# Folding tiles onto 128 columns on TensorE and adding two of four tiles on VectorE in the last layer of a graph network

**Profile.** One profiled execution on the slowest core, in us unless ns is written; L12 is line 12 of the kernel. 1 busy time (PEld: TensorE's weight loads), 2 busy tenths in 40 slices (PEclk: granted clock), 3 DMA queues, 4 the chain that ended last, 5 costly groups with the idle time before them and its releaser, 6 DMA issues. The chain is left out here.

```text
span 31098.7 us, 504773 instructions
## 1 busy us (share of the span) xinstructions
PE 23947.7 (77%) x109314; PEld 18480.6 (59%) x109315; DVE 24179.3 (78%) x32356; ACT 18212.9 (59%) x66913; POOL 18895.2 (61%) x21358
## 2 busy tenths in 40 slices
PE   0000004887667888989989999999999999999999
PEld 0000002443223774444458888888888888888888
DVE  7700004887888666666679999999999999999999
ACT  0000001554333653333359989988998998998998
POOL 0777773776664006777756656666665665665665
PEclk9999998556999779999989999999999999999999
DMA  2111116885111006777779999999999999998999
GB/s 90 31 29 32 29 29 208 257 258 142 25 25 22 19 15 230 260 250 259 260 247 356 356 333 356 356 346 341 356 356 331 356 356 332 356 356 326 356 356 326
DMA packets 2649695, 7252.58 MB, mean 233 GB/s; under 512 B 1572986, under 2 KB 2063642, under 8 KB 2227516
## 3 DMA queue, kind: packets, MB, share of 16 engines
q1 hardware_dynamic: 1845260, 6330.76, 55.4%
q0 software_dynamic: 694720, 730.46, 10.2%
q10 hardware_dynamic: 109680, 190.99, 1.6%
HBM read 6103.15 MB, written 1147.36 MB: 233 GB/s over the span
## 5 line engine op out<-in xcount | busy, mean ns | idle before, releaser
L1719 POOL DMA_INDIRECT e_got<-round_table,e_index x9696 | 9181.4, 947 | 5331.9 <-ACT e_weight L1769 2605.1
L1890 DVE TENSOR_TENSOR e_weight<-e_weight,e_wide 128x2048 f32<-128x2048 f32 x7272 | 9710.8, 1390 | 183.9 <-DMA e_weight<-edge_weights 100.4
L1820 PE MATMUL e_node<-e_weight,e_hot 128*128 128x256 f32 x38784 | 9012.7, 386 | 115.1 <-DVE e_weight L1890 115.1
L1769 ACT ACTIVATE e_weight<-e_weight,e_got 128x32 f32<-128x32 f32 x38784 | 8453.1, 306 | 129.8 <-DMA e_weight<-edge_weights 129.8
L1820 PEld LDWEIGHTS e_node<-e_weight,e_hot 128*128 128x128 f32 x38784 | 7216.1, 191 | 1007.1 <-issue 117.7
L1820 PE MATMUL e_wide<-e_weight,e_hot 128*128 128x256 f32 x19392 | 4580.9, 379 | 0.0
L1820 PEld LDWEIGHTS e_wide<-e_weight,e_hot 128*128 128x128 f32 x19392 | 3684.5, 190 | 501.0
L752 POOL DMA_INDIRECT g_got<-second_table,g_index x3232 | 3066.2, 949 | 933.1 <-issue 749.6
L695 PE MATMUL t_turned<-ident,t_group 128*32 128x128 f32 x49 | 11.7, 417 | 4141.9 <-POOL t_group L686 4141.9
L1546 PE MATMUL g_weight_ps<-w,g_hidden 128*128 128x512 f32 x6464 | 3032.3, 613 | 175.2 <-DVE g_weight L1587 158.3
L777 ACT ACTIVATE e_hot<-iota,neglo 128x128 f32<-128x128 f32 x9696 | 3062.4, 386 | 13.6 <-DVE e_state L1950 13.6
(11 more groups left out here) (302 smaller groups left out, 30905.6 us busy)
## 6 DMA issues: line engine op xcount, KB each, us to landing
e_weight<-edge_weights SPq DMA_DIRECT2D x2424, 2048.0 KB
edge_weights<-g_weight SPq DMA_DIRECT2D x808, 1024.0 KB
e_got<-round_table,e_index POOLq DMA_INDIRECT x9696
edge_hidden<-h_hidden ACTq DMA_DIRECT2D x404, 256.0 KB, 4.0
g_hidden<-edge_hidden SPq DMA_DIRECT2D x808, 128.0 KB
g_got<-second_table,g_index POOLq DMA_INDIRECT x3232
s_rows<-edge_attr SPq DMA_DIRECT2D x284, 176.0 KB, 2.8
edges_by_src<-pad ACTq DMA_DIRECT2D x16, 2020.0 KB, 34.9
```

Of the source, the lines that this page charges most:

```text
L1719: g_.indirect_dma_start(got[q][:, u, :], None, k.round_table, bass.IndirectOffsetOnAxis(ap=index[q // 2][:, at:at + 1], axis=0)).then_inc( ...
L1769: half = a_.activation(w, w, ACT.Copy, scale=got[q][:, V - 1, f:f + 1])
L1820: last = t_.matmul(into, hot[q][:, u, :], weight[q][:, u, m * FOLD:(m + 1) * FOLD], start=m == 0, stop=m == 3)
L1890: v.tensor_tensor(w, w, x, ALU.mult).then_inc(done, 1)
```

**Timings so far.**

- time, median of 3 (range): 31118.01 us (31101.3 to 31140.88)
- profiled execution, its own time: 31100.47 us
- span of the profile: 31098.7 us
- TensorE, VectorE, ScalarE, GpSimd busy over the span: 77%, 78%, 59%, 61%
- chain that ended last: fold matmuls (L1820): 27% into e_node, 13% into e_wide
- chain that ended last: node-sum matmuls (L1842): 6%
- VectorE scale, 2048 / 1024 / 512 columns (from 12000 us on): 2277 / 1214 / 680 ns mean
- VectorE reduction of the fourth tile, 1024 columns: 1208 ns mean
- VectorE fold of 256 columns: 424 ns mean

**Computes.**

```python
w_e = (eh @ en2_w.T + en2_b).reshape(-1, D, D)      # once, one 32x32 matrix for each edge
for _ in range(STEPS):                              # STEPS = 6, D = 32
    msg = jnp.einsum('ei,eio->eo', out[src], w_e)
    agg = jax.ops.segment_sum(msg, dst, num_segments=n_nodes) + conv_bias
    m = jax.nn.relu(agg)
    h = _gru_cell(m, h, gru_wih, gru_whh, gru_bih, gru_bhh)
    out = h
```

**Change tried.**

- TensorE's fold slices are 128 columns wide and not 256: a tile takes eight matmuls of 128 columns in place of four of 256. The three folded tiles lie side by side in one bank of PSUM.
- VectorE folds all three with one reduction of 384 columns, in place of one of 512 and one of 256.
- VectorE's two scales of 2048 and 512 columns become one of 2560; ScalarE takes the other half of the third tile.
- Tiles 0 and 1 are added into a new node-sum array in SBUF by VectorE, one chunk later than before, at offsets that VectorE now reads from the table. TensorE adds up only tiles 2 and 3. Once per step VectorE adds the two arrays of sums.

```diff
--- before.py
+++ after.py
@@ -1647,9 +1647,10 @@
     chunks = k.TURNS * Q
     W = 2 * D
     WIDE = D * D
-    FOLD = 256
+    FOLD = 128
     V = U - 1
     HALF = D // 2
+    ADDED = 2
     with ExitStack() as ctx:
         sb = lambda n, sh, d=F32: ctx.enter_context(nc.sbuf_tensor(n, sh, d))
         sem = semaphores(k, ctx)
@@ -1664,15 +1665,16 @@
         fresh = [sb(f"e_fresh{h}", [P, G, D]) for h in range(2)]
         apart = [sb(f"e_apart{h}", [P, G, D]) for h in range(2)]
         conv_wide = sb("e_conv_wide", [P, 512 // D, D])
+        near_sums = sb("e_near_sums", [P, k.NB, D])
         node_ps, wide_ps = (ctx.enter_context(nc.psum_tensor(f"e_{n}", [P, 1024], F32)) for n in ("node", "wide"))
         sums = ctx.enter_context(nc.psum_tensor("e_sums", [P, 2048], F32))
         landed, base = k.landed_last, 0
         loaded = [sem(f"e_loaded{q}") for q in range(Q)]
         copied, started = sem("e_copied"), sem("e_started")
-        near, made, scaled_a, scaled_v, scaled_b, msg_made, free = (
-            sem(f"e_{n}") for n in ("near", "made", "scaled_a", "scaled_v", "scaled_b", "msg_made", "free"))
-        spread_x, halved, reached_a, reached, folded_a, folded_c = (
-            sem(f"e_{n}") for n in ("spread_x", "halved", "reached_a", "reached", "folded_a", "folded_c"))
+        near, made, scaled_a, scaled_b, msg_made, free = (
+            sem(f"e_{n}") for n in ("near", "made", "scaled_a", "scaled_b", "msg_made", "free"))
+        spread_x, halved, reached, folded, summed = (
+            sem(f"e_{n}") for n in ("spread_x", "halved", "reached", "folded", "summed"))
         t_stored = sem("et_stored")
         r_ready, r_turned, r_flat, r_done, r_squashed, r_fresh, r_tanh, r_next, r_steps = (
             sem(f"er_{n}") for n in ("ready", "turned", "flat", "done", "squashed", "fresh", "tanh", "next", "steps"))
@@ -1764,7 +1766,7 @@
                     act.wait_ge(scaled_b, n + Q)
                     a_.activation(x_ps, got[q][:, :, :].rearrange("p u i -> p (u i)"), ACT.Copy).then_inc(spread_x, 1)
                     act.wait_ge(loaded[q], (r * k.TURNS + i) * 16 + 16)
-                    for f in range(HALF):
+                    for f in range(HALF, D):
                         w = weight[q][:, V - 1, f * D:(f + 1) * D]
                         half = a_.activation(w, w, ACT.Copy, scale=got[q][:, V - 1, f:f + 1])
                     half.then_inc(halved, 1)
@@ -1815,30 +1817,28 @@
 
                 n = r * chunks + i * Q + q
 
-                def fold_in(u, into):
-                    for m in range(4):
-                        last = t_.matmul(into, hot[q][:, u, :], weight[q][:, u, m * FOLD:(m + 1) * FOLD], start=m == 0, stop=m == 3)
+                def fold_in(u):
+                    into = node_ps[:, q % 2 * 512 + u * FOLD:q % 2 * 512 + (u + 1) * FOLD]
+                    for m in range(WIDE // FOLD):
+                        last = t_.matmul(into, hot[q][:, u, :], weight[q][:, u, m * FOLD:(m + 1) * FOLD],
+                                         start=m == 0, stop=m == WIDE // FOLD - 1)
                     return last
 
                 pe.wait_ge(made, n + 1)
-                pe.wait_ge(folded_a, n + 1)
+                pe.wait_ge(folded, n + 1)
                 pe.wait_ge(scaled_a, n + 1)
                 for u in range(2):
-                    last = fold_in(u, node_ps[:, q % 2 * 512 + u * FOLD:q % 2 * 512 + (u + 1) * FOLD])
-                last.then_inc(reached_a, 1)
-                pe.wait_ge(folded_c, n + 1)
-                pe.wait_ge(scaled_v, n + 1)
+                    fold_in(u)
                 pe.wait_ge(halved, n + (Q + 1))
-                fold_in(2, wide_ps[:, 0:FOLD]).then_inc(reached, 1)
+                fold_in(2).then_inc(reached, 1)
 
             def add_up(r, i, q):
 
                 n = r * chunks + i * Q + q
                 at = blocks_of(k, pe, s, i * Q + q)
-                pe.wait_ge(folded_a, n + 3)
-                pe.wait_ge(folded_c, n + 2)
+                pe.wait_ge(folded, n + 3)
                 pe.wait_ge(msg_made, n + (Q + 1))
-                for u in range(U):
+                for u in range(ADDED, U):
                     last = t_.matmul(sums[:, bass.ds(at[u] * D, D)], k.ident[:, :] if u < V else hot[q][:, u, :], msg[q][:, u, :],
                                      start=False, stop=True, skip_group_check=True)
                 last.then_inc(free, 1)
@@ -1889,38 +1889,45 @@
             def scale(w, x, done):
                 v.tensor_tensor(w, w, x, ALU.mult).then_inc(done, 1)
 
-            def fold(q, u, n, columns, done):
-                v.tensor_reduce(msg[q][:, u:u + n, :], columns.rearrange("p (u i o) -> p u o i", u=n, o=D), AXX, ALU.add).then_inc(done, 1)
-
-            def fold_c(r, i, q):
+            def fold(r, i, q):
 
                 dve.wait_ge(reached, r * chunks + i * Q + (q + Q + 1))
-                fold(q, 2, 1, wide_ps[:, 0:FOLD], folded_c)
-
-            def fold_a(r, i, q):
-
-                dve.wait_ge(reached_a, r * chunks + i * Q + (q + 1))
-                fold(q, 0, 2, node_ps[:, q % 2 * 512:(q % 2 + 1) * 512], folded_a)
+                v.tensor_reduce(msg[q][:, 0:V, :], node_ps[:, q % 2 * 512:q % 2 * 512 + V * FOLD].rearrange("p (u i o) -> p u o i", u=V, o=D),
+                                AXX, ALU.add).then_inc(folded, 1)
+
+            def add(r, i, q, at, u):
+
+                n = r * chunks + i * Q + q
+                dve.wait_ge(folded, n + 3)
+                dve.wait_ge(summed, n * ADDED + (r + (u + 1)))
+                to = near_sums[:, bass.ds(at[u], 1), :].rearrange("p a f -> p (a f)")
+                v.tensor_tensor(to, to, msg[q][:, u, :], ALU.add).then_inc(summed, 1)
+
+            def ago(r, i, q, n):
+
+                return (r, i, q - n) if q >= n else (r, i - 1, q - n + Q)
 
             def turn(r, i, opening=False):
                 for q in range(Q):
                     n = r * chunks + i * Q + q
-                    past = (r, i, q - 1) if q >= 1 else (r, i - 1, Q - 1)
+                    past = ago(r, i, q, 2) if q >= 2 or not opening else None
+                    if past:
+                        at = blocks_of(k, dve, s, past[1] * Q + past[2])
                     dve.wait_ge(loaded[q], (r * k.TURNS + i) * 16 + 16)
                     dve.wait_ge(spread_x, n + 1)
-                    scale(weight[q][:, 0:2, :].rearrange("p u (i o) -> p (u i) o", o=D),
-                          x_ps[:, 0:2 * D].unsqueeze(2).to_broadcast([P, 2 * D, D]), scaled_a)
-                    scale(weight[q][:, 2, HALF * D:].rearrange("p (i o) -> p i o", o=D),
-                          x_ps[:, 2 * D + HALF:3 * D].unsqueeze(2).to_broadcast([P, HALF, D]), scaled_v)
+                    scale(weight[q][:, :, :].rearrange("p u (i o) -> p (u i) o", o=D)[:, 0:2 * D + HALF, :],
+                          x_ps[:, 0:2 * D + HALF].unsqueeze(2).to_broadcast([P, 2 * D + HALF, D]), scaled_a)
+                    if past:
+                        add(*past, at, 0)
                     scale(weight[q][:, V, :].rearrange("p (o i) -> p o i", i=D),
                           x_ps[:, V * D:U * D].unsqueeze(1).to_broadcast([P, D, D]), scaled_b)
-                    if q >= 1 or not opening:
-                        fold_c(*past)
+                    if past:
+                        add(*past, at, 1)
                     dve.wait_ge(scaled_b, n + (Q + 1))
                     dve.wait_ge(free, n + 1)
                     v.tensor_reduce(msg[q][:, V, :], weight[q][:, V, :].rearrange("p (o i) -> p o i", i=D), AXX, ALU.add).then_inc(msg_made, 1)
                     if q >= 1 or not opening:
-                        fold_a(*past)
+                        fold(*ago(r, i, q, 1))
 
             v.tensor_copy(state[:, :, D:W], k.H[:, :, :]).then_inc(r_next, 1)
             v.tensor_copy(conv_wide[:, :, :], k.conv_b[:, :].unsqueeze(1).to_broadcast([P, 512 // D, D])).then_inc(r_next, 1)
@@ -1929,18 +1936,25 @@
                 v.memset(flat[h][W:W + 1, :], 1.0).then_inc(r_next, 1)
             dve.sem_inc(scaled_b, Q)
             dve.sem_inc(msg_made, Q)
-            dve.sem_inc(folded_a, 2)
-            dve.sem_inc(folded_c, 1)
+            dve.sem_inc(folded, 2)
+            v.memset(near_sums[:, :, :], 0.0).then_inc(summed, 1)
             with dve.Fori(0, STEPS) as r:
                 turn(r, 0, opening=True)
                 with dve.Fori(1, k.TURNS) as i:
                     turn(r, i)
-                fold_c(r, k.TURNS - 1, Q - 1)
-                fold_a(r, k.TURNS - 1, Q - 1)
+                end = k.TURNS - 1
+                fold(r, end, Q - 1)
+                for q in range(Q - 2, Q):
+                    at = blocks_of(k, dve, s, end * Q + q)
+                    for u in range(ADDED):
+                        add(r, end, q, at, u)
+                dve.wait_ge(summed, (r + 1) * (chunks * ADDED + 1))
                 dve.wait_ge(free, (r + 1) * chunks + Q)
                 dve.sem_inc(passed, 1)
```

(6 more changed lines are left out.)

**Effect.** New time over old: 0.9813, so faster.

| | before | after |
|---|---|---|
| time, median (range) | 31120.91 us (31101.05 to 31171.38) | 30541.04 us (30523.58 to 30571.82) |
| span of the profile | 31098.7 us | 30580.5 us |
| chunk in a steady stretch, start to start | 6.07 us | 5.80 us |
| TensorE / VectorE busy in 22000 to 22300 us | 300.00 / 299.90 us | 299.69 / 294.48 us |

The ratio of after to before is 0.9813, interval 0.9803 to 0.9824: 1.9% faster.

A forecast was written before the change was run, and what follows sets the result against it. TensorE, VectorE and DMA were all taken to bound the 6.07 us chunk. At 5.88 us a chunk, 0.19 x 2,424 = 460 us saved, less about 20 given back, led to 30680 us, range 30420 to 31500.

The forecast's parts named there:

- That TensorE and VectorE both fill the chunk, so that both must be relieved: In a last-layer chunk of 6.07 us both engines are busy nearly throughout, so both must be shortened; the smallest saving decides.
- TensorE at 5.7 us, from 0.111 us a record of 128 columns: TensorE's chunk after the change: 48 records at 0.111 us plus 4 at 0.101 give 5.7 us; folding costs the same, sums half.
- The rival of 0.128 us a record: 128-column records run at the whole eight-record burst's pace; TensorE needs 6.5 us a chunk, time near 32200 us; slower given 0.20.
- VectorE at 5.8 us: VectorE's chunk after the change: instructions of 6.2 us less 0.42 us of overlap give 5.8 us, adds at most 0.22 together or each.
- DMA at 5.8 us, from 0.95 of 6.07: The DMA engines, busy 0.95 of the 6.07 us chunk, need 5.8 us a chunk, with no more bytes.
- The loss of 0.08 to 0.18 us a chunk for limits that don't overlap (5.88 us taken): Three limits at 5.7 to 5.8 us a chunk seldom overlap perfectly, so 5.88 us a chunk was taken.
- About 20 us given back for the longer end of a step: The extra sum and clearing in the six steps give back about 20 us of the 460 us saved.

**Why the prediction was right.**

The main cause of the gain: TensorE's stream sets the time of a chunk before and after, and the change cut it from 5.26 + 0.81 = 6.07 us to 5.44 + 0.36 = 5.80 us. With one slice in eight of TensorE's folding left out the chunk fell to 5.68 us, so TensorE was the limit after the change; with a quarter of the weights not loaded it stayed at 5.81. Over 2,424 chunks 0.27 us is 654 us; 580 were measured (31120.91 to 30541.04 us, ratio 0.9813, interval 0.9803 to 0.9824).

The prediction was that TensorE, VectorE and the DMA engines all stand close to the old chunk, and that the smallest saving decides.

- **That TensorE and VectorE both fill the chunk, so that both must be relieved:** right, and shown by the two halves of the change. The folding part alone (slices of 128 columns, one fold for three tiles, all adds still on TensorE) left TensorE with 6.25 us a chunk, and the kernel took 31561.9 us (ratio 1.0129). The adding part alone (VectorE adds two tiles, folds on 256 columns as before) left VectorE with 6.18 us, and it took 31397.31 us (1.0078). Each alone is slower than before; together they are 1.9% faster. VectorE had a little to spare before: without the two adds (0.11 and 0.10 us) the 6.18 would be 5.97 of the 6.07 us. The wider folding on VectorE pays for the adds, and the adds that TensorE loses pay for the narrower folds.
- **TensorE at 5.7 us, from 0.111 us a record of 128 columns:** the mechanism was right, the size a little low. The records take 0.113 us and the total is 5.80. The gain on TensorE is in the node sums, 0.81 to 0.36 us, as forecast; the folding, forecast to cost the same, costs 0.18 us more. The Trainium skill, "TensorE: Matmul & The Clock Gate", section "LDWEIGHTS (loading the stationary operand)", gives a weight load as its columns divided by 1.2 in ns; an estimate from it for 128 columns is 107 ns. The trace comes near it: records of 32 columns come every 101 ns before and every 90 ns after, and of 128 every 113 ns, while those of 256 need 219.
- **The rival of 0.128 us a record,** with the time near 32200 us: refuted by the same 0.113. The eight-record burst from which it was taken, in another layer, begins at 10603.06 us after a wait, and its mean holds that start. The view from its second record on gives (0.95 - 0.276)/6 = 0.112 us:

```profile
10603.27 0.95 PE L1230 MATMUL a_sums<-a_load,a_hot 128*128 128x132 f32 x7
```

- **VectorE at 5.8 us:** an upper bound that held; it needs 5.68 us, as the chunk was with a lighter TensorE, at a DMA share of 1.00 and, with a quarter of the loads left out too, of 0.81. The adds were taken at up to 0.22 us each; they cost 0.10 or 0.11 from start to start.
- **DMA at 5.8 us, from 0.95 of 6.07:** this step failed, and it was luck that it did no harm, since TensorE needs 5.80 us anyway. A busy share of 0.95 was read as a need of 5.8 us. With seven of the eight slices folded on TensorE the chunk ran in 5.68 us with the same bytes, at 380 GB/s, and with a quarter of the weights not loaded the changed kernel stayed at 5.81 us. The transfers do not set the chunk. The Trainium skill, "DMA: Bandwidth & Descriptors", section "Bandwidth", puts the HBM side at about 358 GB/s a core with both cores of a domain streaming; here, with one core, the trace shows 355 before, 372 after and 380 with the lighter TensorE, the last two above that figure.
- **The loss of 0.08 to 0.18 us a chunk for limits that don't overlap (5.88 us taken):** mis-sized. From 18600 to 20700 us TensorE waits 5.4 us in all, and the chunk is 5.80 us. The term made the forecast 0.08 x 2,424 = 194 us too long.
- **About 20 us given back for the longer end of a step:** too small, as 654 - 580 = 74 us were given back. The two errors have opposite signs, and 194 - 54 = 140 is why the forecast of 30680 us was 139 us too high. Of what was given back, the longer end of a step itself is the small part: TensorE's wait for VectorE's sums there rose from 12.6 to 25.0 us over six steps, and the 20 us were near enough for that. The prediction had no term for two larger parts. TensorE's wait for VectorE's scaling rose from 88.8 to 132.6 us, where gathered rows land late; with a quarter of the weight loads left out it was 90.3 us and the kernel took 30466.3 us, 75 us less. And the node update between two steps ran at half the clock (0.50) four times in six and not once in six, at about 13 us each time. Whether the change brings the slow updates about isn't shown: they came once with the folding part alone, twice with the adding part alone, and the profile of each kernel is of one execution.

**What to carry to other kernels.**

Where two engines fill the same period, a trade between them has to be counted on both at once: a part that loses alone can be what makes the other part pay. Price each engine by distances of starts in a stretch where it alone never waits, since an engine that is always busy in the record can still be following another by 0.1 us. And a DMA share near one need not mean that the transfers set the period: here it meant that small transfers came late, which cost little while VectorE had 0.12 us to spare. Take bytes away and look. The same spare time shows up in a list of waits, so a long wait of an engine that isn't the limit is no loss.

**What the runs showed of the hardware.**

Halving the columns of a float32 matmul record from 256 to 128 halved its time nearly, 219 to 113 ns, though each record reloads its 128 x 128 weights; going on to 32 columns leaves 101 ns (90 ns, as (24009.04 - 24008.68)/4, behind the 128-column records). The lines 101 ns and 219/256 ns a column cross at 118 columns, so the corner, as an estimate from these figures, lies close to 128.

TensorE's clock can differ from one pass to the next of the same work. Between two steps it waits for VectorE's sums, 4.16 us at the end of the first step and 4.18 at the end of the second, and then does the same matmuls in 18 us at a granted clock of 0.91 or in 31 us at 0.50 (1.2 of 2.4 GHz). Before the change the wait was 2.1 us, and one of six passes was slow. The two waits are as good as equal, so their length alone doesn't decide it; what does is open.

Close to the end of each step the gathers become far heavier for the DMA engines. In the changed kernel, the view of the DMA queues for 18200 to 18270 us and then for 18360 to 18430 us:

```profile
q0 software_dynamic: 1536, 0.79, 4.7%
```

```profile
q0 software_dynamic: 910, 0.46, 35.9%
```

Fewer packets take 35.9% in place of 4.7% of the engines' time, and the rate falls from 374 to 260 GB/s. The kernel before shows the same dip (235 GB/s in 20940 to 20980 us), so it is not the change's. What makes these gathers slow, whether the rows that they ask for or something else, was not tried.
